# Second feed-forward: a batch is added to X behind the other stream's inner normalisation; loops written out; first stage's reciprocal in another place

## What was changed

Three things. Every `Fori` loop of the stages L0 to L2f is written out as a Python loop, so that the round number is a constant on all engines. In L2f, VectorE's order in a round becomes norm 0, inner 1, add 0 of the round before, norm 1 of the next round, inner 0, add 1; GpSimd's powers follow that order, and the orders of TensorE and ScalarE stay as they were. In L0, the last of the four accumulations for the second half of the tokens moves from before the yield to behind it; the attention's instructions of that step, the reciprocal of line 766 and the product of line 769, are issued at that yield, and so now come before the accumulation.

```diff
     def rounds(eng):
-        if nb > 2:
-            with eng.Fori(0, nb // 2 - 1) as i:
-                yield i, True
-        yield nb // 2 - 1, False
+        for i in range(nb // 2):
+            yield i, i + 1 < nb // 2
...
-                with sp.Fori(1, nb // 2) as i:
+                for i in range(1, nb // 2):
                     for p in pair:
                         p["sync_next"](sp, i)
...
-            def dve_head(dve, i):
+            def dve_norm(dve, i):
                 f.ln_stats(dve, s, i, steps[0], XR[:, i, x])
                 f.ln_apply(dve, s, i, XR[:, i, x])
...
-            def dve_tail(dve, i):
+            def dve_inner(dve, i):
...
                 ins.then_inc(Gl.ready, 1)
-                yield
-                yield
+
+            def dve_add(dve, i):
                 dve.wait_ge(b[0].ready, b[0].n(s, i, "Y") + 1)
                 xt = XR[:, i, x].rearrange("p a b -> p (a b)")
                 dve.tensor_tensor(xt, bank(c0), xt, ALU.add).then_inc(b[0].free, 1)
...
         def pool(pool):
             begin(pool, s)
-            halves_first(pair, "pool", pool)
-            for i, more in rounds(pool):
-                halves(pair, "pool", pool, i, more)
+            pair[1]["pool_norm"](pool, 0)
+            for i in range(nb // 2):
+                pair[0]["pool_norm"](pool, i)
+                pair[1]["pool_inner"](pool, i)
+                if i + 1 < nb // 2:
+                    pair[1]["pool_norm"](pool, i + 1)
+                pair[0]["pool_inner"](pool, i)
...
-            halves_first(pair, "dve", dve)
+            last = nb // 2 - 1
+            pair[1]["norm"](dve, 0)
+            for i in range(nb // 2):
+                pair[0]["norm"](dve, i)
+                pair[1]["inner"](dve, i)
+                if i:
+                    pair[0]["add"](dve, i - 1)
+                if i < last:
+                    pair[1]["norm"](dve, i + 1)
+                pair[0]["inner"](dve, i)
+                pair[1]["add"](dve, i)
+            pair[0]["add"](dve, last)
             dve.wait_ge(dve_steps, step.done)
             dve.sem_clear(dve_steps)
-            for i, more in rounds(dve):
-                steps[0] = step = Steps()
-                halves(pair, "dve", dve, i, more)
-                dve.wait_ge(dve_steps, step.done)
-                dve.sem_clear(dve_steps)
...
             normalise(dve, i, 1, step)
-            for hh in range(PH):
+            for hh in range(PH - 1):
                 accumulate(dve, i, 1, hh, step)
             yield
+            accumulate(dve, i, 1, PH - 1, step)
             combine(dve, i, 1, step)
             yield
...
         def loops(eng):
-            yield 0
-            with eng.Fori(1, nb - 3) as i:
-                yield i
-            yield from range(nb - 3, nb)
+            yield from range(nb)
```

More of the change, by code:

```diff
@@ L1182, in act_tail, with pool_norm, pool_inner @@
                 yield
-            def pool_head(pool, i):
+            def pool_norm(pool, i):
                 f.ln_power(pool, s, i)
-                yield
-                yield
-                yield
-            def pool_tail(pool, i):
+            def pool_inner(pool, i):
                 pool.wait_ge(vl.ready, vl.n(s, i) + 1)
                 pool.tensor_tensor(rs, var, minus_half[:, 0:NT], ALU.pow).then_inc(rl.ready, 1)
-                yield
-                yield
-                yield
-            def dve_head(dve, i):
+            def dve_norm(dve, i):
                 f.ln_stats(dve, s, i, steps[0], XR[:, i, x])
                 f.ln_apply(dve, s, i, XR[:, i, x])
-                yield
-                yield
-                yield
-            def dve_tail(dve, i):
+            def dve_inner(dve, i):
                 step = steps[0]
@@ L1228, in dve_tail @@
                 dve.memset(pad[:, 4 * x + 2:4 * x + 3], 0.0).then_inc(updated, 1)
-                yield
             return dict(pe_head=pe_head, pe_tail=pe_tail, act_head=act_head, act_tail=act_tail,
-                        pool_head=pool_head, pool_tail=pool_tail, dve_head=dve_head, dve_tail=dve_tail)
+                        pool_norm=pool_norm, pool_inner=pool_inner, norm=dve_norm, inner=dve_inner, add=dve_add)
         pair = [stream(x) for x in range(2)]
```

## The computation

```python
def _L0_xattn_ref(query, key, value, ...):              # 16 heads of 16 channels
    scores = jnp.einsum('bhqd,bhkd->bhqk', Q, K) / np.sqrt(HEAD_DIM)
    weights = jax.nn.softmax(scores, axis=-1)
    ctx = jnp.einsum('bhqk,bhkd->bhqd', weights, V)
    return jnp.einsum('bse,ef->bsf', ctx, Wo) + bo

def _L0_ffn_ref(hidden_states, ...):                    # a gated MLP and 1024 small experts by product keys
    ...
    w = jax.nn.silu(w) * jax.nn.softmax(scores, axis=-1)
    experts_states = jnp.einsum('bthk,bthkd->btd', w, ue)
    return mlp + experts_states

def _L2_ffn_ref(x, W_fc, ln_w, ln_b, W_proj):           # weights rounded to -1, 0, 1
    h = jnp.einsum('btd,hd->bth', x, absmean(W_fc))     # 256 -> 1024
    h = jax.nn.gelu(h, approximate=False)
    h = layernorm(h, ln_w, ln_b)                        # the inner normalisation
    return jnp.einsum('bth,dh->btd', h, absmean(W_proj))

x = x + _L0_xattn_ref(_layernorm(x), ctx, ctx, ...)
x = x + _L0_ffn_ref(_layernorm(x), ...)
...
x = x + _L2_ffn_ref(_layernorm(x), ...)
```

## The kernel as it stood

| | before |
|---|---|
| time, median of 3 runs | 5082.96 us |
| profiled execution: time, span | 5080.49 us, 5078.7 us |
| TensorE matmuls: busy, share of the span, instructions | 4179.0 us, 82%, 24740 |
| VectorE: busy, share, instructions | 2611.6 us, 51%, 6085 |
| mean granted TensorE clock | 0.894 |
| instruction queues (two): packets, MB | 139 and 109, 2.28 and 0.89 |
| chain that ended last, shares | PE 45%, issue 29%, DVE 15%, POOL 5%, ACT 5% |

### Its profile

How to read it: one execution, slowest core, us unless ns; L and a number is a source line. 1 busy time by engine, 2 the same in 40 slices (tenths; PEclk the granted TensorE clock), 3 DMA queues, 4 the chain that set the end, 5 groups by cost and what they waited for, 6 DMA issues and landing times.

```text
span 5078.7 us, 71689 instructions
## 1 busy us (share of the span) xinstructions
PE 4179.0 (82%) x24740; PEld 2998.1 (59%) x24740; DVE 2611.6 (51%) x6085; ACT 1897.1 (37%) x3956; POOL 943.3 (19%) x806
## 2 busy tenths in 40 slices
PE   5899999977688888788888887787677788599997
PEld 3677777766565555555565555455355555486665
DVE  2888888873344545444454454677422355421113
ACT  1555555542344444444444443222222233112221
POOL 0322222220122222222222221000000000140004
PEclk7999999997799989988998899788788899599999
DMA  3000000002000000000000000100000102121113
GB/s 106 2 1 1 1 1 1 0 5 75 3 1 2 1 2 1 2 1 1 2 1 1 1 1 1 62 4 3 0 0 0 53 5 76 38 71 42 45 46 112
DMA packets 73848, 97.71 MB, mean 19 GB/s; under 512 B 8044, under 2 KB 62336, under 8 KB 73472
## 3 DMA queue, kind: packets, MB, share of 16 engines
q1 hardware_dynamic: 63648, 74.08, 4.5%
q0 software_dynamic: 6144, 16.79, 1.0%
q10 hardware_dynamic: 3808, 3.67, 0.2%
HBM read 63.31 MB, written 31.20 MB: 19 GB/s over the span
## 4 chain that ended last, share of the span: by engine, by line
PE 45%; issue 29%; DVE 15%; POOL 5%; ACT 5%; DMA 0%; DVEq 0%; SPq 0%; POOLq 0%; ACTq 0%; another core or an unknown queue 0%
PE psum L2365 6%; PE psum L1492 5%; PE psum L2479 4%; DVE arena L766 3%; PE psum L1507 2%; PE psum L2490 2%; PE psum L1900 2%; PE psum L598 2%; ACT arena L2525 2%; PE psum L539 2%; DVE arena L2124 2%; POOL small L2578 2%; PE psum L544 1%; PE psum L520 1%; PE psum L1464 1%
## 5 line engine op out<-in xcount | busy, mean ns | idle before, releaser
L2479 PE MATMUL psum<-arena 128*128 128x256 f32 (+1 forms) x1536 | 404.2, 424 | 44.5 <-ACT arena L2547 44.5
L2365 PE MATMUL psum<-arena,hT 128*128 128x512 f32 x768 | 379.5, 649 | 39.7 <-ACT hT L2502 39.7
L2479 PEld LDWEIGHTS psum<-arena 128*128 128x128 f32 (+1 forms) x1536 | 307.8, 206 | 137.5 <-issue 66.3
L370 POOL TENSOR_TENSOR rstd<-variance,minus_half 128x2 f32<-128x2 f32 x128 | 90.9, 711 | 1444.6 <-DVE variance L356 1444.6
L2056 POOL TENSOR_TENSOR arena<-arena 128x1024 f32<-128x1024 f32 x128 | 271.6, 2136 | 430.5 <-DVE arena L2115 245.5
L2365 PEld LDWEIGHTS psum<-arena,hT 128*128 128x128 f32 x768 | 156.4, 211 | 224.9 <-issue 220.5
L2525 ACT ACTIVATE arena<-arena,small 128x256 f32<-128x256 f32 (+1 forms) x512 | 225.0, 443 | 138.5 <-DVE small L2647 138.5
L2689 DVE SCALAR_TENSOR_TENSOR arena<-psum,cols,arena 128x256 f32<-128x256 f32 x192 | 91.0, 480 | 359.4 <-PE psum L2479 198.3
L1492 PE MATMUL psum<-arena 128*128 x568 | 266.9, 592 | 0.0
L1900 PE MATMUL psum<-hT,arena 128*128 128x256 f32 x1024 | 236.9, 385 | 5.9 <-DVE arena L2082 5.9
L2574 POOL TENSOR_TENSOR arena<-arena 128x256 f32<-128x256 f32 x256 | 182.3, 738 | 281.7 <-ACT arena L2507 280.3
(11 more groups left out here) (308 smaller groups left out, 9075.1 us busy)
## 6 DMA issues: line engine op xcount, KB each, us to landing
arena<-L_sorted SPq DMA_DIRECT2D x71, 128.0 KB, 2.1
L_sorted_out<-arena SPq DMA_DIRECT2D x71, 128.0 KB, 1.7
L_sorted<-arena SPq DMA_DIRECT2D x17, 512.0 KB, 6.4
arena<-in_ctx SPq DMA_DIRECT2D x64, 77.0 KB
arena<-in_L3f_g SPq DMA_DIRECT2D x9, 512.0 KB, 8.3
arena<-in_L3f_u SPq DMA_DIRECT2D x9, 512.0 KB, 8.4
arena<-in_L3f_d SPq DMA_DIRECT2D x9, 512.0 KB, 9.2
out<-X SPq DMA_DIRECT2D x16, 256.0 KB, 2.5
```

Source lines behind the costliest of these rows:

```text
L2365: ins = pe.matmul(bank(c0 + c), hT[:, k, j * P:(j + 1) * P], wt["wqkv"][:, k, c * INNER:(c + 1) * INNER], start=k == 0, stop=k == KD - 1)
L2479: ins = pe.matmul(psum[0:M, c0 + c, 0:TOK], wt["w1"][:, k, at + m * P:at + m * P + M], hsT[:, k, :], start=k == 0, stop=k == KD - 1)
```

## Forecast, written ahead of the run

TensorE was taken to set the pace where the change acts, its idle time being what counts. Savings of 50, 42, 28 and 15 us, about 135 us, less 10 us for the clock, gave 4958 us, between 4905 and 5010 us.

## Measured

The edit saved 3.3% of the run time.

The change takes the kernel from 5083.68 us to 4918.55 us (medians of 4 runs each; 5078.82 to 5085.59 and 4903.10 to 4927.44 us): the ratio is 0.9673, 95% interval 0.9644 to 0.9703, or 165 us less. The four runs after lie up to 24 us apart, those before 7 us.

The account below looks back on a forecast made before the run.

Parts of the forecast that it names:

- 135 us of waits: Sum of the forecast savings: 50 us in L2f, 42 in L0, 28 in L1f and 15 for the other loops.
- 10 us for the clock: Whole kernel: 10 us taken off the forecast saving because the granted clock moves with TensorE's gaps.
- 8 gaps of 6.5 us: L2f: normalising before the other stream's add hides nearly all of TensorE's 6.50 us idling; 8 x 6.2, about 50 us off.
- 3 of the 4 us: L0: the reciprocal starts about 4 us sooner, ahead of the last accumulation; 3 us in each of 14 rounds, 42 us off.
- 4 us a round: L1f: looped round 228.13 us, step into the written-out one 224.20 us; 4 us for each of 7 rounds, 28 us off.
- register work in every wait: Looped stages: writing the loops out takes register work out of every wait; sized in L1f at 28 us.
- The other loops: Loops of L0, L1x, L2x and L2f: writing them out brings another 15 us together.
- The strongest way to slower: Instruction fetch: some 100 more packets each holding an engine 2 us cost 200 us, ending near 5150 us; chance of slower 0.03.

## Looking back

### Why the kernel came out faster, as forecast, but 40 us below the forecast time

The main cause of the measured 165 us is that two orders of VectorE's work no longer hold TensorE up: with both orders changed and the loops kept, the kernel took 115.6 us less, 55.6 us with the order in L2f alone and 55.8 us with that in L0 alone. Writing the loops out, alone, brought 49.6 us. The forecast was 4958 us, 125 us less: 135 us of waits less 10 us for the clock. (L0 is all of layer 0; L1x and L2x are the attention of layers 1 and 2, L1f and L2f their feed-forward.)

- L2f, forecast 50 us from 8 gaps of 6.5 us ahead of TensorE's transposes of G, the hidden layer: the mechanism was right, the idle time 9 us too high. TensorE's wait ahead of the transposes fell from 91.2 to 39.5 us, 51.7 us; 10.3 us came back as a wait for ScalarE's copies ahead of the next product, which the forecast did not have. With this order alone the stage still lost 59 us, since TensorE's busy time also fell by 17.6 us, 13.4 us of it in these transposes: the 16 behind the gap took 3.45 us and take 1.91 us without it.
- L0, forecast 42 us, 3 of the 4 us that TensorE waits for the attention's reciprocal in each of 14 rounds: the idle time was right, the sum too small. With the accumulation behind the reciprocal and nothing else changed, the stage lost 63.2 us. Of TensorE's waits 58.4 us went and 18.8 us came back, 12.0 us for VectorE's products of the feed-forward and 6.8 us for its later combination, which the forecast had in time; in all the stage has 40.1 us less idle time. The other 23.1 us are again less busy time: 25.8 us in the two groups of matmuls right behind the removed wait (18.9 and 6.9 us), of which 2.7 us were lost again elsewhere.
- L1f, forecast 28 us from 4 us a round: alone the loops gave 24.0 us there, in the whole change 16.0 us. TensorE's idle time fell by nearly what was forecast in both, 25.5 and 26.7 us, and its busy time rose by 1.5 and 10.7 us. The forecast put the cost into register work in every wait; the trace has most of it in one place, the border between two rounds. VectorE idled 2.38 to 2.65 us there, 15.1 us in six such waits, and TensorE's wait for the normalised input fell by 16.7 us when the loops were written out. A round of L2f, which is shorter, had only 0.40 us at the same place.
- The other loops, forecast 15 us together for L0, L1x, L2x and L2f: alone these gave 0.3, 5.5, -0.9 and 4.8 us. The attention of L3, whose rounds the diff also writes out, was overlooked and gave 15.3 us, all of it TensorE's busy time at a higher granted clock (0.94 for 0.88). Why the clock rose there and fell in L2x stays open.
- The step that failed is the 10 us taken off because the granted clock moves with TensorE's gaps: over the whole kernel the direction was wrong. For the same 24740 matmuls TensorE's busy time fell from 4179.0 to 4149.3 us, 29.7 us less, where the forecast had 10 us to pay: a miss of 40 us. The rest of the 154.3 us between the two profiled executions, 124.6 us, is idle time, for which the forecast had 135 us. The clock rose where the orders were changed, from 0.94 to 0.96 in L0 and from 0.86 to 0.92 in L2f with each alone (23.1 and 17.6 us less busy time). In L1f and L2x it went the way of the forecast: 10.7 and 13.0 us more busy time in the whole change, at 0.90 for 0.91 and 0.76 for 0.79, though the idle time fell there too. For the two orders the rows were at hand before: right behind the gap of 6.50 us the granted clock was 0.56, behind that of 4.06 us in L0 it was 0.62, and in a product in full run 1.00.
- The strongest way to slower that the forecast named, some 100 more packets of instructions that each hold an engine 2 us: the two instruction queues went from 248 to 309 packets and from 3.17 to 4.20 MB, and the kernel with nothing but the loops written out, with the same 309 packets, was 49.6 us faster. That single packets held an engine is not excluded by that.

The granted clock behind the gaps, in windows of the kernel before (the last three columns are the granted clock, the DMA share and GB/s): transposes behind 6.50 us, a product in full run, matmuls behind 4.06 us in L0; and, in the second fence, the same transposes after the change.

```profile
3700.50:3704.10 3.60, 3.51 (x19) 3.51 (x20) 1.78 (x7) 2.36 (x6) 0.70 (x1) 0.56 0.00 0
...
3737.00:3743.00 6.00, 6.00 (x29) 5.29 (x28) 0.00 (x0) 0.80 (x1) 0.00 (x0) 1.00 0.00 0
893.70:898.20 4.50, 4.46 (x14) 3.46 (x15) 2.40 (x3) 0.00 (x0) 1.08 (x2) 0.62 0.00 0
```

```profile
3646.70:3648.80 2.10, 2.10 (x20) 2.02 (x19) 1.63 (x6) 1.27 (x3) 0.00 (x0) 1.00 0.00 0
```

A clock of 1.00 is the level of 2.4 GHz, one of 0.50 that of 1.2 GHz; 0.56 and 0.62 are windows that lie mostly at the lower one. The Trainium skill, "TensorE: Matmul & The Clock Gate", section "Part 1: The HAM clock gate", says "the default state is throttled, and activity releases the throttle"; the trace agrees, with 0.56 behind a gap of 6.50 us and 1.00 where the same transposes follow a product directly.

### What to carry to other kernels

When two streams share an engine that works in order, an instruction that waits for the other stream's result, or whose own result is needed late, belongs behind whatever the busiest engine needs next. In L2f a 0.69 us addition, waiting for the other stream, stood ahead of the normalisation that TensorE needed; in L0 an accumulation stood ahead of the 3.35 us reciprocal that it needed. Each exchange, alone, was worth 56 us. Cost a removed long gap of TensorE as the gap and, in addition, the slow work right behind it, read from the durations of the same instructions with and without a gap (3.45 against 1.91 us); in L0 and L2f the second part was 37% and 30% of the stage's gain. That holds for the gaps of 4.06 and 6.50 us here; in L1f and L2x idle time went too, and the busy time did not fall. A hardware loop's price is read at its border, on the engine that starts the round's chain, stage by stage (24.0 us in L1f, 0.3 us in L0), and a round that is already written out beside the loop gives its size.

### What the runs showed of the hardware that was not expected

At the border of L1f's looped rounds, whose body is long (314 of VectorE's instructions), VectorE idled 2.38 to 2.65 us in six waits that have no cause in the profile, and in L2f (41 instructions) 0.39 to 0.41 us; with the loops written out there is no such wait in L1f. ScalarE idled there too, 12.9 us in sum over L1f. In L0 (103 instructions) VectorE waits at the border for ScalarE, with the loop and without it (27.0 and 29.5 us in twelve such waits), and writing the loop out moved the stage by 0.3 us; a wait of L1f's size could lie hidden in these. The Trainium skill, "Runtime: NRT & Kernel Launch", section "Instruction fetch mechanics", says that a taken branch whose target is not in the window of code held in the engine makes it wait for a DMA fetch of the target. The long and the short body agree with that; that the fetch is what fills the 2.6 us was not tested.

A loop also repeats a table load of ScalarE (1.28 us each): the kernel has 25 fewer of ScalarE's instructions after the change (3956 to 3931), all of them table loads in the listing of its groups, 13 of them in L1f and 6 each in L2x and L3's attention. What they alone are worth was not measured.

With nothing but the accumulation of L0 moved, it met GpSimd's additions, and its two instructions (lines 2115 and 2124), which take 1.28 and 1.29 us in the median, took 3.00 and 3.03 us (timeline):

```profile
893.21 5.63 POOL L2056 TENSOR_TENSOR arena<-arena 128x1024 f32<-128x1024 f32 x3 [11.33 <-ACT arena L1975]
...
896.93 3.00 DVE L2115 SCALAR_TENSOR_TENSOR arena<-arena,small 128x1024 f32<-128x1024 f32 x1
...
899.96 3.03 DVE L2124 SCALAR_TENSOR_TENSOR arena<-arena,small 128x1024 f32<-128x1024 f32 x1
900.01 1.90 POOL L2056 TENSOR_TENSOR arena<-arena 128x1024 f32<-128x1024 f32 x1 [1.16 <-DVE arena L2115]
```

Line 2115 went from 171.8 to 192.2 us in sum; single ones of up to 2.93 us were there before. The Trainium skill, "SBUF — State Buffer", section "🔬 SBUF: two separate sides", calls the port pair that VectorE and GpSimd share "an exclusive lock, not a bandwidth split" for such instructions; the trace agrees, as line 2124 took 1.74 us longer than its 1.29 us beside GpSimd's instruction of 1.90 us, and ended 1.1 us after it. The stage lost its 63.2 us all the same.
